# An LSTM's recurrent weights as two scaled float16 parts in place of three bfloat16 parts

### What does this kernel compute?

```python
def lstm_forward(x, h0, Wx, Wh, b):
    Hd = h0.shape[1]
    xW = jnp.einsum('ntd,dg->ntg', x, Wx) + b
    c0 = jnp.zeros_like(h0)
    def step(carry, xw_t):
        prev_h, prev_c = carry
        a = xw_t + prev_h @ Wh
        i = jax.nn.sigmoid(a[:, :Hd])
        f = jax.nn.sigmoid(a[:, Hd:2 * Hd])
        o = jax.nn.sigmoid(a[:, 2 * Hd:3 * Hd])
        g = jnp.tanh(a[:, 3 * Hd:])
        next_c = f * prev_c + i * g
        next_h = o * jnp.tanh(next_c)
        return ((next_h, next_c), next_h)
    (_, _), hs = jax.lax.scan(step, (h0, c0), jnp.swapaxes(xW, 0, 1))
    return jnp.swapaxes(hs, 0, 1)
...
x = x + attn0(cond0(x, cond), ...)               # mixture of experts, then two Mamba scans
x = x + ffn0(rnn(x, cond, ...), weight)          # a tanh RNN, ternary weights
x = x + attn1(lstm_forward(x, cond, Wx, Wh, b), Wr, Wk, Wv, Wo, decay, ln_w)
x = x + ffn1(haar(x, cond, ...), ...)            # gate, router, experts, short convolution
```

### Which lines change?

The recurrent weights are divided by a bound and split in two float16 parts, so that a step has 4 gates x (2 + 2) = 16 products. The bound is the sum over the partitions of the largest absolute weight of each. It is worked out in the first stage (an Abs on ScalarE, a maximum on VectorE, a product with ones on TensorE, small operations), scales `WxLs`, `WhLs` and the bias, and gives `gscale`, the scale of the gates' tanh. That scale was a constant, and is now a column with one value for each partition.

```diff
@@ -110,7 +110,8 @@
         brest = sb("brest", [96, D])
         bmid = sb("bmid", [96, D], BF16)
         bL3 = sb("bL3", [96, D], BF16)
-        Wh3 = sb("Wh3", [128, 3, 4 * D], BF16)
+        Wh2 = sb("Wh2", [128, 2, 4 * D], F16)
+        hmax, hbound, hscale, gscale = (sb(n, [128, 1]) for n in ("hmax", "hbound", "hscale", "gscale"))
         wrest = sb("wrest", [128, 4 * D])
         H0 = sb("H0", [128, B])
         dscale = sb("dscale", [128, T])
@@ -235,6 +236,7 @@
         c2v = sb("c2v", [128, B])
         cb12 = sb("cb12", [128, 2])
         prep_c2h = sem("prep_c2h")
+        h_abs, h_max, h_sum, h_bound, h_scale = (sem("prep_wh_" + n) for n in ("abs", "max", "sum", "bound", "scale"))
         ones = sb("ones_", [128, 128])
         cw = sb("cond_weights", [128, B, E])
         f_cond = sem("cond_weighted")
@@ -762,11 +764,13 @@
                 if th:
 
                     L = 3 * D
-                    did(eng.tensor_scalar(WxLs[:, 0:L], w("WxL")[:, 0:L], LIFT / 2, None, ALU.mult))
-                    did(eng.tensor_scalar(WxLs[:, L:], w("WxL")[:, L:], LIFT, None, ALU.mult))
-                    did(eng.tensor_scalar(WhLs[:, 0:L], w("WhL")[:, 0:L], 0.5, None, ALU.mult))
-                    after(eng.tensor_copy(WhLs[:, L:], w("WhL")[:, L:]))
-                    after(eng.tensor_scalar(bLs[:, :], w("bL")[0:96, :], w("gate_lift")[0:96, :], None, ALU.mult))
+                    eng.wait_ge(h_scale, 4)
+                    did(eng.tensor_scalar(WxLs[:, 0:L], w("WxL")[:, 0:L], hscale[:, 0:1], LIFT / 2, ALU.mult, ALU.mult))
+                    did(eng.tensor_scalar(WxLs[:, L:], w("WxL")[:, L:], hscale[:, 0:1], LIFT, ALU.mult, ALU.mult))
+                    did(eng.tensor_scalar(WhLs[:, 0:L], w("WhL")[:, 0:L], hscale[:, 0:1], 0.5, ALU.mult, ALU.mult))
+                    after(eng.tensor_scalar(WhLs[:, L:], w("WhL")[:, L:], hscale[:, 0:1], 1.0, ALU.mult, ALU.mult))
+                    after(eng.tensor_scalar(bLs[:, :], w("bL")[0:96, :], w("gate_lift")[0:96, :], hscale[0:96, 0:1],
+                                            ALU.mult, ALU.mult))
                     after(eng.tensor_copy(bL3[:, :], bLs[:, :]))
                     after(eng.tensor_tensor(brest[:, :], bLs[:, :], bL3[:, :], ALU.subtract))
                     after(eng.tensor_copy(bmid[:, :], brest[:, :]))
@@ -778,11 +782,9 @@
                     did(eng.tensor_scalar(w("Wd"), w("Wd"), 0.5, None, ALU.mult))
                     did(eng.tensor_scalar(bias2[:, :], w("frb"), 2.0, None, ALU.mult))
 
-                    for i in range(3):
-                        left = WhLs if i == 0 else wrest
-                        after(eng.tensor_copy(Wh3[:, i, :], left[:, :]))
-                        if i < 2:
-                            after(eng.tensor_tensor(wrest[:, :], left[:, :], Wh3[:, i, :], ALU.subtract))
+                    after(eng.tensor_copy(Wh2[:, 0, :], WhLs[:, :]))
+                    after(eng.tensor_tensor(wrest[:, :], WhLs[:, :], Wh2[:, 0, :], ALU.subtract))
+                    after(eng.tensor_copy(Wh2[:, 1, :], wrest[:, :]))
                 eng.wait_ge(m_in, th + 1)
                 eng.tensor_copy(uin[0][:, th * HB:(th + 1) * HB, DC - 1:],
                                 uin[1][:, th * HB:(th + 1) * HB, :DC - 2:-1]).then_inc(m_rev, 1)
@@ -821,6 +823,9 @@
                     eng.wait_ge(prep_act, 8)
                     eng.matmul(PS[:, 1, 24:25], ones[:, :], asum[:, :], start=True, stop=True,
                                skip_group_check=True)
+                    eng.wait_ge(h_max, 1)
+                    eng.matmul(PS[:, 1, 32:33], ones[:, :], hmax[:, :], start=True, stop=True,
+                               skip_group_check=True).then_inc(h_sum, 1)
                     eng.wait_ge(prep_c2h, 1)
                     eng.matmul(PS[:, 1, 8:8 + B], w("C2T"), c2h[:, :], start=True, stop=True,
                                skip_group_check=True).then_inc(prep_pe, 1)
@@ -860,6 +865,7 @@
                     eng.wait_ge(loaded["consts"], 16)
 
                     eng.activation(absw[:, :], w("WqT"), ACT.Abs).then_inc(prep_act, 1)
+                    eng.activation(wrest[:, :], w("WhL"), ACT.Abs).then_inc(h_abs, 1)
                     eng.preload_act_table_set("natural_log_exp_and_others")
                     for d, tag in enumerate("fb"):
                         eng.activation(Aneg[:, d, :], w("Alog_" + tag), ACT.Exp).then_inc(prep_act, 1)
@@ -880,6 +886,8 @@
                     eng.wait_ge(prep_pe, 2)
                     eng.activation(gate[:, :], PS[:, 1, 8:8 + B], ACT.Tanh, scale=0.25, bias=cb12[:, 1:2])\
                        .then_inc(prep_act, 1)
+                    eng.wait_ge(h_sum, 1)
+                    eng.activation(hbound[:, :], PS[:, 1, 32:33], ACT.Copy).then_inc(h_bound, 1)
                     eng.activation(bF[:, :], PS[:, 1, 16:17], ACT.Identity, bias=w("bfuse")).then_inc(prep_act, 1)
                     eng.activation(qscale[:, :], PS[:, 1, 24:25], ACT.Copy, scale=1.0 / (D * D))\
                        .then_inc(prep_act, 1)
@@ -920,6 +928,8 @@
                 eng.wait_ge(prep_act, 2)
                 did(eng.tensor_scalar(sgd[:, :], sgd[:, :], 1e-7, None, ALU.max))
                 did(eng.tensor_reduce(asum[:, :], absw[:, :], AX_X, ALU.add))
+                eng.wait_ge(h_abs, 1)
+                eng.tensor_reduce(hmax[:, :], wrest[:, :], AX_X, ALU.max).then_inc(h_max, 1)
                 for d, tag in enumerate("fb"):
                     eng.tensor_reduce(mwo[:, d, :], w("WoutT_" + tag).rearrange("p (h e) -> p h e", e=D), AX_X,
                                       ALU.add).then_inc(f_mwo, 1)
@@ -940,6 +950,13 @@
                 eng.wait_ge(prep_act, 11)
 
                 did(eng.tensor_scalar(g1[:, :], gate[:, :], 0.5, 1.5, ALU.mult, ALU.add))
+                eng.wait_ge(h_bound, 1)
+                eng.tensor_scalar(hbound[:, :], hbound[:, :], 1e-20, None, ALU.max).then_inc(h_scale, 1)
+                eng.wait_ge(h_scale, 1)
+                eng.tensor_scalar(gscale[:, :], hbound[:, :], 1.0 / (LIFT * LIFT), None, ALU.mult).then_inc(h_scale, 1)
+                eng.reciprocal(hscale[:, :], hbound[:, :]).then_inc(h_scale, 1)
+                eng.wait_ge(h_scale, 3)
+                eng.tensor_scalar(hscale[:, :], hscale[:, :], LIFT, None, ALU.mult).then_inc(h_scale, 1)
 
                 after(eng.tensor_scalar(qscale[:, :], qscale[:, :], 1e-5, None, ALU.max))
                 did(eng.tensor_scalar(qthr[:, 0:1], qscale[:, :], 0.5, None, ALU.mult))
@@ -1141,11 +1158,11 @@
                                     stop=True, skip_group_check=True)
             else:
 
-                for part, ready, weights in ((0, l_hi, (0, 1, 2)), (1, l_lo, (0, 1))):
+                for part, ready in ((0, l_hi), (1, l_lo)):
                     eng.wait_ge(ready, t)
-                    for i in weights:
+                    for i in range(2):
                         for g in range(G4):
-                            mm = eng.matmul(into(g, WIDE), Wh3[:, i, g * 128:(g + 1) * 128],
+                            mm = eng.matmul(into(g, WIDE), Wh2[:, i, g * 128:(g + 1) * 128],
                                             hp[:, (t - 1) % 2, part, :], start=False, stop=True,
                                             skip_group_check=True)
             mm.then_inc(l_mm, 1)
@@ -1850,7 +1867,7 @@
                             eng.wait_ge(l_h, t - 1)
                         eng.activation(gt[:, t % 2, 0:G4, :],
                                        PS[:, LB[c % 2], s * G4 * B:(s + 1) * G4 * B]
-                                       .rearrange("p (g b) -> p g b", b=B), ACT.Tanh, scale=1.0 / LIFT)\
+                                       .rearrange("p (g b) -> p g b", b=B), ACT.Tanh, scale=gscale[:, 0:1])\
                            .then_inc(l_g, 1)
                         if c < NCH:
                             rnn_tanh(eng, c * CH + s)
```

### What did one profiled run look like?

The page is one execution under the profiler, slowest core; times in us unless marked ns, Lnnn a source line. Parts: engine busy times, 40 slices in busy tenths (PEclk is TensorE's granted clock), DMA queues, the critical chain, the costliest instruction groups (busy, mean ns, idle before and its releaser), DMA issues. The chain is left out here.

```text
span 733.9 us, 16019 instructions
## 1 busy us (share of the span) xinstructions
PE 612.8 (83%) x5807; PEld 452.6 (62%) x5807; DVE 567.3 (77%) x1443; ACT 455.8 (62%) x1129; POOL 409.7 (56%) x400
## 2 busy tenths in 40 slices
PE   7999678678786887878788878989999999998875
PEld 4333356476564665646667777777677767676555
DVE  3432999999999999999999999556666666666654
ACT  2434788988989999989969885343333343333221
POOL 0641599997999979999999897100110111201120
PEclk9999899979999899998898999999999999999977
DMA  9102134322243222423132231000000000000000
GB/s 369 67 0 79 43 93 147 97 59 72 94 144 97 62 70 86 139 84 90 58 101 80 84 96 44 2 3 2 2 3 6 2 6 6 2 6 2 6 4 8
DMA packets 21423, 44.40 MB, mean 60 GB/s; under 512 B 2400, under 2 KB 3552, under 8 KB 20960
## 3 DMA queue, kind: packets, MB, share of 16 engines
q1 hardware_dynamic: 21344, 43.37, 18.6%
HBM read 42.31 MB, written 1.05 MB: 59 GB/s over the span
## 5 line engine op out<-in xcount | busy, mean ns | idle before, releaser
L1211 PE MATMUL PS<-cf,hC 128*128 128x128 f32 x1024 | 142.3, 284 | 29.6 <-DVE hC L1395 13.8
L1211 PEld LDWEIGHTS PS<-cf,hC 128*128 128x128 f32 x1024 | 121.7, 148 | 52.8 <-POOL hC L1368 22.0
L1148 PEld LDWEIGHTS PS<-hp,Wh 128*128 128x128 bf16 x2540 | 78.6, 96 | 67.6 <-DVE hp L1887 66.8
L1368 POOL TENSOR_TENSOR hC<-p,Crow 128x1024 f32<-128x1024 f32 x43 | 101.6, 2365 | 16.2 <-DVE p L1408 15.9
L1148 PE MATMUL PS<-hp,Wh 128*128 128x48 f16 x2540 | 92.1, 184 | 19.7 <-DVE hp L1887 16.3
L1851 ACT ACTIVATE gt<-PS 128x32 f32<-128x32 f32 x128 | 25.3, 198 | 132.8 <-PE PS L1148 125.1
L1338 POOL TENSOR_TENSOR mid<-dtu,Brow 128x1024 f32<-128x1024 f32 x43 | 103.0, 2398 | 7.8 <-DVE dtu L601 5.6
L1408 DVE TENSOR_TENSOR_SCAN p<-PS,mid 128x1024 f32<-128x1024 f32 x44 | 100.1, 2281 | 3.5 <-POOL mid L1338 1.5
L1408 DVE TENSOR_TENSOR_SCAN p<-mid,PS 128x1024 f32<-128x1024 f32 x42 | 95.3, 2276 | 3.2 <-ACT mid L1290 1.6
L1290 ACT ACTIVATE PS<-dt,Aneg 128x512 f32<-128x512 f32 x130 | 84.2, 681 | 8.9 <-DVE p L1408 4.2
L1305 ACT ACTIVATE p<-dtuT,p 128x256 f32<-128x256 f32 x190 | 82.2, 498 | 2.7 <-PE PS L1234 2.3
(11 more groups left out here) (352 smaller groups left out, 1263.4 us busy)
## 6 DMA issues: line engine op xcount, KB each, us to landing
Crow<-rows_bc SPq DMA_DIRECT2D x66, 256.0 KB, 3.2
Brow<-rows_bc SPq DMA_DIRECT2D x65, 256.0 KB, 3.5
p<-pack SPq DMA_DIRECT2D x1, 4133.0 KB, 16.5
cb<-conb SPq DMA_DIRECT2D x1, 1184.0 KB, 18.9
p<-pack SPq DMA_DIRECT2D x1, 1024.0 KB, 7.3
p<-pack SPq DMA_DIRECT2D x1, 528.5 KB, 3.8
rows_bc<-dtr SPq DMA_DIRECT2D x4, 128.0 KB, 3.1
y<-res SPq DMA_DIRECT2D x8, 64.0 KB, 1.6
```

The lines of the kernel that those rows point to most:

```text
L1148: mm = eng.matmul(into(g, WIDE), Wh3[:, i, g * 128:(g + 1) * 128], hp[:, (t - 1) % 2, part, :], start=False, stop=True, skip_group_check=True)
L1211: mm = eng.matmul(PS[:, YB[q], at:at + 128], hC[g % RING][:, h, (2 * q + b) * 128:(2 * q + b + 1) * 128], ident, start=(n == 0 and at == 0 ...
L1368: eng.tensor_tensor(hC[g % RING], hst[g % RING], Crow[:, j % CROWS, :].unsqueeze(1).to_broadcast([128, 2, HALF]), ALU.mult)\
```

### How fast was the old version?

| what | before |
|---|---|
| time, median of 3 | 733.4 us |
| time of the profiled execution, its span | 735.63 us, 733.9 us |
| PE busy, PEld busy | 612.8 us (83%), 452.6 us (62%) |
| DVE, ACT, POOL busy | 567.3 us (77%), 455.8 us (62%), 409.7 us (56%) |
| chain that ended last: L1148, L1851, L1858, L1874, L1878, L1887 | 12%, 2%, 2%, 2%, 2%, 2% of the span |
| L1148, recurrent products (128x48) | x2540, 184 ns each |
| L1851, tanh of the gates (128x32) | x128, 198 ns each |
| L1148 weight loads between 470 and 700 us | x2376, first at 470.9, last at 700.0 us |
| L1851 executions that waited for L1148 in that window | 118, 116.4 us in all |
| L894, ScalarE pass of 128x512 in the first stage | 0.60 us each |
| granted clock, 500 to 600 and 600 to 700 us | 1.00, 1.00 of full |

### Did it help?

The kernel now needs 3.0% more time.

The changed kernel takes 756.25 us, the median of 4 runs (755.37 to 758.48), against 733.74 us before: a ratio of 1.0299, 95% interval 1.0264 to 1.0334. It is 22.5 us slower.

A forecast was written before the change was run, and what follows sets the result against it. The prediction took the LSTM's recurrence, 128 steps one after another, to set the time. Its sum was 733.4 - 3 (late steps) + 10.9 (column) + 0.7 (preparation) = 742 us, range 736 to 746.

The forecast's parts named there:

- the removed products give nothing in an undisturbed step: LSTM step: four of 20 products go, sparing TensorE 0.11 us, but it waits for the state's second part; gain about nothing.
- the column costs 0.085 us a step, 10.9 us in all: Gates' tanh, on the LSTM's chain: a column as scale instead of a constant adds 0.085 x 128 = 10.9 us.
- the preparation costs 0.7 us: First stage: a ScalarE pass, a VectorE reduction and five small operations, mostly beside TensorE, add 0.7 us.
- late steps give back 3 us: LSTM steps where TensorE comes late behind other products: of some 5 us lost above 1.90 us a step, 3 return.

### Why was the prediction wrong?

It forecast slower, by 8.6 us, with 742 us in a range of 736 to 746; the kernel takes 756.25 us. The direction and the largest term of the sum were right, one term was missing, and a smaller one was too large. With 12.46 us for the missing term and 0.4 us in place of the 3 us given back, the sum would have been 757 us.

**The main cause has two halves of about equal size.** The column operand of the gates' tanh costs 11 us: put alone into the kernel before it made the 127 steps 11.36 us longer (258.41 us against 247.05) and the kernel 745.1 us. The other half, 12 us, is TensorE's clock: with more filling products in the changed kernel, and nothing else changed, the clock in the six stretches of 40 us from 460 to 700 us, which had been 0.81 to 1.00, was 1.00 in all, and the steps became 12.46 us shorter (257.46 us against 269.92), the kernel 746.47 us.

- **That the removed products give nothing in an undisturbed step: right.** The prediction said that TensorE, with eight products on the state's first part in place of twelve, is done 0.11 us sooner and waits for the second part. With the 16 float16 products put alone into the kernel before the step stayed at 1.91 us, and 0.57 us pass from its first product to what follows, as with 20.
- **That the column costs 0.085 us a step, 10.9 us in all: right.** The tanh went from 198 to 287 ns, the step from 1.91 to 2.00 us. It was read from two pairs of ScalarE operations of the kernel before, a small tanh with a column as bias against one without (268 and 178 ns) and an Exp with a column as scale against an Abs (0.40 and 0.30 us). Both differences carried over to this operation, and the time lay fully on the chain. The Trainium skill says the same in "ScalarE: Activation LUTs", section "What ACT_TABLE_LOAD costs": a per-partition pointer operand adds about 93 ns to an activation. The trace agrees, with 89 ns.
- **That the preparation costs 0.7 us: right for the first stage, not shown for the whole.** The stage's last output came 0.67 us later. Behind it the LSTM's first step started at times from 455.93 to 459.39 us in five traces, in no order that follows the preparation, so its share in the kernel's time can't be told.
- **That late steps give back 3 us: too much.** With the two float16 parts alone, 127 steps took 0.4 us less in the execution traced (246.66 us against 247.05), and the kernel's median was no shorter (736.02 us against 734.32).
- **The step that failed: the sum had no term for the clock.** The prediction took the durations of TensorE at full clock and let them stand, though it said itself that TensorE would wait inside each step and that each step would grow. In a step before, TensorE stood still for about 0.3 us; the longer step adds 0.1 us to that (0.41 us with the column alone), and the missing products leave another 0.11 us (4 x 0.028, an estimate) between the two groups. The products that fill the gaps were left at their number, which had held the clock before. With the column alone the clock had one fall, near 460 us; with the fewer products alone it held, in the execution traced, but for a fall near the last steps that the kernel before has too; with both it fell four times between 488 and 664 us and for 10 us near the last steps. While it is down, a step is bound by TensorE alone: four products of the output stage took 0.96 us of the chain where 0.50 us is what they take at full clock, and steps lasted up to 2.95 us.

The granted clock in the records is 0.50 or 1.00 of full, with averages between where a stretch holds both; these are the two levels of 1.2 and 2.4 GHz. The Trainium skill, "TensorE: Matmul & The Clock Gate", Part 1, describes a gate with these two states that is set by how busy TensorE has been lately. The runs agree: work that computes nothing of use brought the clock from 0.81 back to 1.00 from 580 to 620 us.

What it was in the steps that let the clock fall, less work or longer gaps, isn't told by these runs, since the added products change both; nor is it told how much is too much, nor which of the two gaps, ahead of the state or between its parts, weighs more.

### What carries over to other kernels?

A column operand of a ScalarE operation on a serial path is paid in each execution: 89 ns times 127 steps here, against 0.4 us that the four products less gave back. Before counting products that go, look at what the group waits for; here the second half of the operand came too late for a shorter first half to matter. And where filling work holds TensorE's clock, a change that takes work out or stretches the loop calls for a new count of the filling: one wide product more in the slots without other products was worth 9.8 us.

### What did the runs show of the hardware that was not expected?

Two changes that each left the clock nearly whole in the execution traced took it down four times between 488 and 664 us together: the mean clock was 0.96 or more in every stretch of 40 us with either alone, and 0.81 to 0.95 in five of six with both. A single gap did not decide it: a wait of 0.67 us ahead of one step stood in the kernel with both changes, where the clock fell, and in the one with the column alone, where it held. And the same kernel may spread: with 16 products and a constant scale nine of ten runs lay between 731.91 and 737.2 us with mean clocks from 0.958 to 0.940, where the kernel before lay within 2.6 us in 13 runs.
